# Local attention: a quarter of the addition of the cosine and sine products is computed on GpSimd instead of VectorE

## What was changed

VectorE's addition covers the first 768 of the 1,024 columns (all 512 of the queries, 256 of the keys). GpSimd adds the last 256 behind the power of the same slice, with a semaphore of its own, for which the scaling waits as well.

```diff
+    SHARE = INNER + INNER // 2
...
-        l_add = signal("l_add")
+        l_add, l_rest = signal("l_add"), signal("l_rest")
...
# VectorE
-                    both = t1[:, b, :, :].rearrange("p a b -> p (a b)")
-                    eng.tensor_tensor(both, both, t2[:, b, :, :].rearrange("p a b -> p (a b)"), ALU.add)\
+                    most = t1[:, b, :, :].rearrange("p a b -> p (a b)")[:, 0:SHARE]
+                    eng.tensor_tensor(most, most, t2[:, b, :, :].rearrange("p a b -> p (a b)")[:, 0:SHARE], ALU.add)\
                        .then_inc(l_add.sem, 1)
 
                 def unit_norm(s):
                     g, b = layer * NS + s, s % 2
                     eng.wait_ge(l_add.sem, after(l_add, g))
+                    eng.wait_ge(l_rest.sem, after(l_rest, g))
                     eng.wait_ge(l_rn.sem, after(l_rn, g))
...
# GpSimd
+                def add_rest():
+                    s = t - L_ROT
+                    g, b = layer * NS + s, s % 2
+                    eng.wait_ge(l_t1.sem, after(l_t1, g))
+                    eng.wait_ge(l_t2.sem, after(l_t2, g))
+                    rest = t1[:, b, :, :].rearrange("p a b -> p (a b)")[:, SHARE:]
+                    eng.tensor_tensor(rest, rest, t2[:, b, :, :].rearrange("p a b -> p (a b)")[:, SHARE:], ALU.add)\
+                       .then_inc(l_rest.sem, 1)
+
                 if active(L_ROT):
                     rotary()
                     inv_norm()
+                    add_rest()
```

More of the change, by code:

```diff
@@ L1423, in _ @@
         def _(eng):
-            begin(eng, x_rstd, x_k, x_topp, x_bo, x_rstd2, l_rn, l_t2, f_yb, f_rstd, f_lo, x_plus)
+            begin(eng, x_rstd, x_k, x_topp, x_bo, x_rstd2, l_rn, l_rest, l_t2, f_yb, f_rstd, f_lo, x_plus)
             eng.memset(vx[:, :, :, :], 0.0).then_inc(setup_p, 1)
```

## The computation

```
def rotary_xpos(q, k):
    ...
    q = q * cos * scale + rotate_half(q) * sin * scale
    k = k * cos / scale + rotate_half(k) * sin / scale
    return (q, k)

def _layer(x, wqkv, qs, ksc, wo, lg, lb, w1, b1, w2, b2):
    ...
    q = l2norm(q) * qs
    k = l2norm(k) * ksc
    q, k = rotary_xpos(q, k)
    o = local_attention(q, k, v)
    o = o.transpose(0, 2, 1, 3).reshape(b, n, INNER)
    x = x + o @ wo
    ...
```

## Baseline

| | before |
|---|---|
| median of 3 runs | 908.24 us (907.87 to 908.39) |
| the profiled execution | 908.21 us, span 906.3 us |
| TensorE busy | 861.6 us (95%) |
| VectorE busy | 805.3 us (89%) |
| ScalarE busy | 687.7 us (76%) |
| GpSimd busy | 576.5 us (64%) |
| VectorE, the addition of the products (L1227) | 64 times, mean 1,225 ns, 78.4 us |
| VectorE, the scaling by the norms (L1235) | 64 times, mean 1,217 ns, 77.9 us |
| GpSimd, the sine products (L1509) | 128 times, mean 1,304 ns, 164.0 us |
| GpSimd, the power (L1518) | 64 times, mean 2,985 ns, 191.1 us |

### Its profile

The page is one execution under the profiler, slowest core; times in us unless marked ns, Lnnn a source line. Parts: engine busy times, 40 slices in busy tenths (PEclk is TensorE's granted clock), DMA queues, the critical chain, the costliest instruction groups (busy, mean ns, idle before and its releaser), DMA issues.

```text
span 906.3 us, 31726 instructions
## 1 busy us (share of the span) xinstructions
PE 861.6 (95%) x11818; PEld 753.0 (83%) x11818; DVE 805.3 (89%) x1827; ACT 687.7 (76%) x1649; POOL 576.5 (64%) x633
## 2 busy tenths in 40 slices
PE   5999999999889999999999899799999999998998
PEld 3688888888668888888888899678888888887998
DVE  3699999998799999999998787699999999997885
ACT  2576766676588999999987566688998999987664
POOL 4567777765576667766665344677766666774663
PEclk9999999999899999999999999899999999999999
DMA  7300100000000000000000000100000000000011
GB/s 201 98 3 3 38 8 3 3 4 3 2 2 3 2 3 3 2 2 3 2 3 2 13 2 2 24 3 2 3 2 3 3 2 3 2 3 2 25 33 40
DMA packets 17879, 12.57 MB, mean 14 GB/s; under 512 B 5012, under 2 KB 16192, under 8 KB 17728
## 3 DMA queue, kind: packets, MB, share of 16 engines
q1 hardware_dynamic: 17728, 10.54, 4.1%
HBM read 8.43 MB, written 2.10 MB: 12 GB/s over the span
## 4 chain that ended last, share of the span: by engine, by line
PE 38%; DVE 22%; POOL 20%; issue 16%; ACT 2%; DVEq 1%; SPq 0%; DMA 0%; POOLq 0%; ACTq 0%
POOL rn L1518 19%; DVE ss L1211 7%; PE ps L485 6%; PE ps L735 5%; PE ps L386 4%; PE ps L430 4%; DVE prob L1256 4%; DVE top L1246 4%; PE ps L719 2%; PE ps L721 2%; PE ps L376 2%; PE ps L720 2%; PE ps L381 2%; DVE rot L1235 1%; DVE ssc L1219 1%
## 5 line engine op out<-in xcount | busy, mean ns | idle before, releaser
L1509 POOL TENSOR_TENSOR t<-raw,tab 128x512 f32<-128x512 f32 x128 | 164.0, 1304 | 140.0 <-DVE rot L1235 134.9
L1518 POOL TENSOR_TENSOR rn<-ssc,nhalf 128x16 f32<-128x16 f32 x64 | 191.1, 2985 | 11.5 <-DVE ssc L1219 5.1
L1071 DVE TENSOR_REDUCE top<-ps 128x8 f32<-128x1024 f32 x64 | 78.0, 1219 | 14.3 <-PE ps L376 11.7
L528 PE MATMUL ps<-wr,hr 128*128 128x512 f32 x192 | 88.2, 459 | 0.0
L626 PEld LDWEIGHTS ps<-vl,probT 128*64 128x64 f32 x1024 | 64.6, 137 | 24.9 <-issue 21.1
L778 ACT ACTIVATE probX<-ps 128x1024 f32<-128x1024 f32 x64 | 65.9, 1029 | 24.7 <-PE ps L386 24.5
L1227 DVE TENSOR_TENSOR t<-t 128x1024 f32<-128x1024 f32 x64 | 78.4, 1225 | 3.4 <-POOL t L1509 1.2
L1201 DVE TENSOR_TENSOR t<-raw,tab 128x1024 f32<-128x1024 f32 x64 | 80.4, 1256 | 0.0
L1211 DVE TENSOR_REDUCE ss<-sq 128x16 f32<-128x1024 f32 x64 | 77.4, 1210 | 2.9 <-ACT sq L885 2.9
L878 ACT ACTIVATE raw<-ps 128x1024 f32<-128x1024 f32 x64 | 65.5, 1023 | 18.9 <-PE ps L530 18.8
L1235 DVE TENSOR_TENSOR rot<-t,rn 128x1024 f32<-128x1024 f32 x64 | 77.9, 1217 | 2.0 <-issue 2.0
(11 more groups left out here) (160 smaller groups left out, 2769.2 us busy)
## 6 DMA issues: line engine op xcount, KB each, us to landing
out_dram<-x_all SPq DMA_DIRECT2D x8, 256.0 KB, 2.3
wqkv<-L_ffn_wqkv_dram SPq DMA_DIRECT2D x2, 768.0 KB, 6.7
w<-L_ffn_w_dram SPq DMA_DIRECT2D x2, 341.0 KB
x_all<-x_dram SPq DMA_DIRECT2D x1, 512.0 KB, 5.4
y_all<-ctx_dram SPq DMA_DIRECT2D x1, 512.0 KB, 6.8
wol<-L_ffn_wo_dram SPq DMA_DIRECT2D x2, 256.0 KB, 5.1
x_all<-x_dram SPq DMA_DIRECT2D x1, 256.0 KB, 3.3
y_all<-ctx_dram SPq DMA_DIRECT2D x1, 256.0 KB, 4.2
```

The costliest lines, as they stand in the source:

```text
L528: eng.matmul(dst, hr[:, b, 0, :], wr[:, 0, w], start=True, stop=False)
L1071: eng.tensor_reduce(top[:, s % 2, 8 * half:8 * half + 8], ps[:, 2 * half:2 * half + 2, :].rearrange("p a (n k) -> p (a n) k", k=128), AX.X ...
L1509: eng.tensor_tensor(w[:, :, :, dst], r[:, :, :, src], bc(tab[:, 1:4:2, dst].unsqueeze(2), [128, 2, HL, H2]), ALU.mult)\
L1518: eng.tensor_tensor(rn[:, b, :], ssc[:, b, :], nhalf[:, :], ALU.pow).then_inc(l_rn.sem, 1)
```

## Measured

The kernel needs nearly the same time, 0.14% more.

| | before | after |
|---|---|---|
| median | 908.12 us | 909.47 us |
| ratio | | 1.0014 (95% interval 1.0008 to 1.0020) |
| span of the profiled execution | 906.3 us | 908.0 us |
| VectorE busy | 805.3 us | 797.0 us |
| GpSimd busy | 576.5 us | 622.2 us |

VectorE lost 8.3 us of work, its steady step became shorter, and the kernel as a whole became 1.35 us longer.

A forecast was written before the change was run, and what follows sets the result against it. VectorE was taken to set the steady pace, TensorE following with about 0.1 us to spare. A gain of 8 us less 2 to 3 us back gave about -5.5 us: 902.7 us, range 896.5 to 910.0.

The forecast's parts named there:

- The pace of the steady steps: Steady attention steps: VectorE's 7.91 us step falls until the longest of three limits, about 7.78 us, holds; TensorE's near 7.8.
- the loop through GpSimd: Steady steps: scaling 1.22, hand-over 0.17, sine products 2.55, power 2.90, new addition 0.7, three hand-overs 0.07 each: about 7.75 us.
- where VectorE sets the pace: Steady steps: VectorE's shortened addition alone would give a step of 7.64 us.
- The new addition: GpSimd, behind the power: 256 columns in about 0.7 us, just held by the 0.97 us before the scaling.
- One figure: VectorE's 1.225 us addition: cutting a quarter of its columns takes about 0.27 us off the step, by proportion.
- The gain of the steady steps: Steady attention steps: 0.13 us saved in each of about 60, 8 us.
- The cost of filling and emptying: First steps of each layer and those overlapping cross-attention or feed-forward, where scaling waits directly for GpSimd: 2 to 3 us back.
- The range and the sign: Whole kernel: 896.5 to 910.0 us, about -5.5 us; faster 0.66, within 0.2% 0.13, slower 0.21.
- The way to a slower time that was named: GpSimd's addition takes 1.0 us or more, loop 8.05 us, scaling waits each step, kernel near 917 us; slower given 0.21.

## Afterwards

### Why the prediction was wrong

**The cause of the measured outcome.** The scaling by the norms on VectorE waits for GpSimd's 256-column addition of 0.73 us. In slices 4 to 29 of each layer there was 0.97 us between the end of the power on GpSimd and the scaling, the addition fits in, and the 52 steps became 0.09 us shorter on average: 4.7 us over both layers. In slices 1 to 3 of the first layer and 0 to 3 of the second that time was 0.09 us, and nearly the whole addition lengthens most of these steps; in the last two slices of each layer the step goes from 7.45 to 7.8 us. Together the ends of the layers lose 6.0 us by the starts of the scalings; 6.0 - 4.7 = 1.3 us is what the kernel became longer (1.35 us in the medians). With the addition divided in slices 4 to 29 alone the kernel took 903.9 us, with it divided in the other slices alone 914.2 us, against 908.3 us of the kernel before beside them. With GpSimd's addition and the wait for it left out the ends of the layers lost 0.4 us, and the kernel took 902.2 us.

**The pace of the steady steps: right.** The prediction said that VectorE's 7.91 us would fall until TensorE, at about 7.8 us, set the pace, with the loop through GpSimd just below. (The loop is the scaling, the sine products, the power and the new addition, on which the next scaling waits.) The step became 7.82 us, and without any addition on GpSimd it was 7.82 us as well, with ScalarE's copy of queries and keys waiting 0.63 us per step for TensorE's projection in both. The first two steps behind the filling show the other two limits: 7.72 and 7.74 us with the loop through GpSimd, in the second layer (7.75 predicted), 7.62 to 7.67 us with GpSimd's addition left out, where VectorE sets the pace (7.64 predicted). The new addition took 0.73 us (0.7 predicted). One figure came out right without its working: VectorE's addition was to lose 0.27 us by proportion, but a quarter of 1.225 us is 0.31 us; it lost 0.27 us.

**The gain of the steady steps: too large.** 0.13 us in about 60 steps were put down as 8 us. It was 0.09 us on average in 52 steps, 4.7 us. A few hundredths in TensorE's pace, read from a gap of 0.12 us, were a third of the gain.

**The cost of filling and emptying: the step that failed.** It was put at 2 to 3 us without a row. The traces show 2.3 us in the first slices of each layer and 0.75 us in the last two, 6.0 us in all. Against the 4.7 us won in the steady steps it turns the gain into a loss. The prediction named the right mechanism there, the scaling that waits directly for GpSimd, but took the slack of one steady step and looked at no first step. The profile page held a hint: the power's mean was 2,985 ns over the kernel and 2,899 ns in the steady steps, so some were much longer. In six of the seven slices named above the power took 3.8 us, and in the seventh (slice 1 of the second layer) the sine products took 1.0 us more (3.55 us for the two). Not all of the loss is the addition's: slice 2 of the second layer took 9.59 us where it was 9.19, and 9.58 us with GpSimd's addition left out.

**Why the first slices had no slack.** In the kernel before the power starts at 245.76 in a first slice, 0.17 us after VectorE's product with the cosines, and takes 3.81 us. In a steady slice the residual addition stands on VectorE between the clamp of the sums of squares (ssc), on which the power waits, and that product; the power then starts first, at 350.89 against 350.93, and takes 2.90 us. The product in that steady slice:

```profile
350.93 1.26 DVE L1201 TENSOR_TENSOR t<-raw,tab 128x1024 f32<-128x1024 f32 x1
```

The first four slices of a layer have no residual yet. With a filler on VectorE in its place, a reduction of 0.41 us whose output nothing reads, the power took 2.91 us in slices 1 and 3 of the first layer and 2.90 or 2.91 us in slices 0, 2 and 3 of the second, and the changed kernel took 903.4 us instead of 909.5. The Trainium skill, page "SBUF — State Buffer", section "Who interferes with whom", says that a VectorE instruction with two inputs in SBUF and a GpSimd instruction that reads SBUF share a read interface, and that the order of their start decides which one is blocked. The traces here agree in three cases: the power is 0.91 us longer when it starts second, the product 0.8 us longer (2.03 against 1.21 us) when it starts during GpSimd's sine products, and a scaling that started during an addition on GpSimd took 1.57 against 1.22 us. In these the blocked one lost a little less than the time that the other had left: 0.91 of 1.05 us, 0.82 of 0.95 us, and 0.35 of 0.50 us. In a fourth case they show hardly any blocking: the product that starts 0.04 us into a power of 2.90 us takes 1.26 us, 0.05 us longer than where it starts first, and with the filler, where it starts 0.16 us into the power, it takes 1.21 us; it is not held back until the power ends. Why the power blocks so little was not followed. So whether the power starts first or second is worth 0.9 us to it and next to nothing to the product.

**The range and the sign.** 909.47 us lies in the range, near its upper end of 910.0, but a gain of 5.5 us was forecast and a small loss was measured. The way to a slower time that was named, an addition of 1.0 us that holds back every steady step, did not happen: it took 0.73 us. That the time still lies in the range is owed to its width and not to the sum: the gain was put 3 us too high and the loss 3 to 4 us too low, both errors to the same side.

### What to carry to other kernels

Work that moves to another engine inside a software pipeline has to be priced in three places: the steady step, the steps in which the pipeline fills, and those in which it empties; the slack of one does not hold in the others, and here a loss of 0.7 us in one first step outweighs the gain of about eight steady steps. Read the slack from a first and a last step of the trace before, and look at a group whose mean is above its usual duration. Where VectorE and GpSimd both read SBUF, look at which of them starts first.

### What the runs showed of the hardware that was not expected

The same power of 128x16 elements on GpSimd took 2.90 or 3.81 us, by whether it started 0.04 us before or 0.16 us after VectorE's product of two SBUF tiles. The profile shows this as a longer instruction and not as idle time. An instruction of 0.41 us of useless work on VectorE, put into seven slices, shortened the changed kernel by 6.0 us; it turned that order round in five of them. The other way round the product lost next to nothing: it took 1.21 to 1.26 us where it started during the power and 1.21 us where it started first.
